# Moving the routing of a mixture into the attention in front of it

**Profile.** How to read it: one execution, slowest core, us unless ns; L and a number is a source line. 1 busy time by engine, 2 the same in 40 slices (tenths; PEclk the granted TensorE clock), 3 DMA queues, 4 the chain that set the end, 5 groups by cost and what they waited for, 6 DMA issues and landing times. The chain is left out here.

```text
span 3003.3 us, 64777 instructions
## 1 busy us (share of the span) xinstructions
PE 2604.1 (87%) x19821; PEld 2191.2 (73%) x19821; DVE 1955.4 (65%) x6103; ACT 1548.2 (52%) x4636; POOL 915.2 (30%) x820
## 2 busy tenths in 40 slices
PE   6984985799996699999967599999999998799996
PEld 4662553566664699999955489999999988467774
DVE  5667323688784688878863567777777788345544
ACT  5875221799995555555562344454444544223332
POOL 2111785211101422222225511111111145436664
PEclk8996755799998799999979799999999999899998
DMA  6003555999401111110024433233323243847767
GB/s 195 2 2 131 90 93 121 309 365 339 152 2 46 63 36 54 36 53 30 34 78 146 172 101 101 86 105 105 102 82 105 78 135 130 330 100 118 114 114 158
DMA packets 241444, 346.39 MB, mean 115 GB/s; under 512 B 30592, under 2 KB 208312, under 8 KB 238112
## 3 DMA queue, kind: packets, MB, share of 16 engines
q1 hardware_dynamic: 202208, 282.08, 29.1%
q0 software_dynamic: 38976, 61.11, 11.1%
HBM read 108.56 MB, written 150.64 MB: 86 GB/s over the span
## 5 line engine op out<-in xcount | busy, mean ns | idle before, releaser
L666 PE MATMUL bank<-norm_t_high,w 128*128 128x256 f32 (+1 forms) x2176 | 446.3, 287 | 8.3 <-DVE w L865 8.3
L830 ACT ACTIVATE probs<-bank,neg_max 128x256 f32<-128x256 f32 (+1 forms) x512 | 224.9, 444 | 406.2 <-DVE inv L946 397.0
L666 PEld LDWEIGHTS bank<-norm_t_high,w 128*128 128x128 f32 x2176 | 362.9, 194 | 9.0 <-issue 9.0
L1269 ACT ACTIVATE probs<-neg_scores,bound 128x256 f32<-128x256 f32 (+1 forms) x768 | 366.9, 486 | 2.9 <-DVE bound L1340 2.4
L666 PE MATMUL bank<-norm_t_low,w 128*128 128x256 f32 (+1 forms) x1088 | 309.7, 285 | 0.0
L1340 DVE CUSTOM_DVE_ANT_0 neg_scores<-bank,table 128x256 f32<-128x256 f32 (+1 forms) x768 | 261.6, 397 | 62.5 <-PE bank L1181 62.5
L981 POOL TENSOR_TENSOR summed<-turned 128x512 f32<-128x512 f32 x64 | 82.5, 1288 | 611.8 <-DVE turned L897 602.0
L3017 POOL DMA_INDIRECT sums<-norm_ffn x127 | 197.3, 1554 | 158.5 <-ACT norm_ffn L2914 119.1
L726 PE MATMUL bank<-k,q 128*128 128x256 f32 (+1 forms) x1536 | 245.4, 296 | 0.0
L952 DVE SCALAR_TENSOR_TENSOR x_sb<-bank,inv,x_sb 128x256 f32<-128x256 f32 (+1 forms) x512 | 224.3, 480 | 29.1 <-DVE inv L946 19.0
L838 ACT ACTIVATE probs_t<-bank 128x384 fp32r<-128x384 f32 (+1 forms) x256 | 139.7, 546 | 198.4 <-PE bank L736 198.1
(11 more groups left out here) (439 smaller groups left out, 6032.5 us busy)
## 6 DMA issues: line engine op xcount, KB each, us to landing
rows<-blank SPq DMA_DIRECT2D x1, 77976.0 KB, 241.1
z<-norm_t_high SPq DMA_DIRECT2D x96, 256.0 KB, 2.5
z<-norm_t_low SPq DMA_DIRECT2D x96, 256.0 KB, 2.5
norm_ffn<-rows SPq DMA_DIRECT2D x127, 152.0 KB, 2.6
weights<-in_experts SPq DMA_DIRECT2D x1, 17024.0 KB, 49.2
q_turned<-halves SPq DMA_DIRECT2D x256, 64.0 KB, 2.0
k_turned<-halves SPq DMA_DIRECT2D x256, 64.0 KB, 2.0
rows<-in_attention SPq DMA_DIRECT2D x7, 1280.0 KB, 6.4
```

The source lines that it names most:

```text
L666: ins = nc.tensor.matmul(out, stationary(a), moving(c), start=(kt == 0 and m == 0), stop=(kt == n - 1 and m == 2))
L830: ins = nc.scalar.activation(probs[j % 2][:, t, 0:width], s_bank[j % 2][:, score_columns(causal, t)], ACT.Exp, bias=neg_max[j % 2][:, t:t ...
L1269: ins = nc.scalar.activation(probs[q % 2][g][:, t, 0:width], neg_scores[g][:, t, 0:width], ACT.Exp, bias=bound[q % 2][:, g, t:t + 1], scal ...
```

**Timings so far.**

| | us |
|---|---|
| median of 3 runs | 3007.59 |
| lowest, highest | 3005.07, 3009.72 |
| the profiled execution | 3005.12 |
| its span in the trace | 3003.3 |
| PE, DVE, ACT, POOL busy in the whole span | 2604.1, 1955.4, 1548.2, 915.2 |
| first attention, from about 26 to 228 | 202 |
| norm and routing of the first mixture, 232 to 299 | 67 |
| its expert loop and the sums after it, 299 to 530 | 231 |

**Computes.**

```python
x = x + L0_attn(layernorm(x))
x = x + L0_ffn(layernorm(x))

def L0_ffn(x):                            # 2048 tokens, C = 256, E = 64, TOPK = 6, CAP = 128
    y_s, g_s = split(x @ w_shared_up)     # 256 -> 2 * 64
    shared = silu(g_s) * y_s @ w_shared_down
    scores = sigmoid(x @ w_gate)
    topk_idx = top_k(scores, 6)
    w = scores[topk_idx] / sum
    pos = rank of the token among those that chose the same expert
    x_disp[expert, pos] = x               # only where pos < 128
    h = silu(x_disp @ w_up[:, :, :32]) * (x_disp @ w_up[:, :, 32:])
    out_r = h @ w_down
    return shared + sum over the 6 experts of w * out_r (0 where pos >= 128)
```

**Change tried.** The norm, the routing and the writing of the rows of batches 0 to 5 go into the quads of the attention (`Places`), each batch some quads after its attention is done; batches 6 and 7 are routed at the head of the mixture's stage. A token's row (336 numbers: 256 of x, 64 gates, the token's number last) is scattered six times into an array in DRAM with a region for each expert, filled with blank rows beforehand; the loop then reads each expert's 128 rows with a plain DMA from SyncE. The sort by one-hot matrices, the table and the gathers are gone. The sigmoid is made from an exponential. The shared expert runs in front of the loop. The weights of the experts are loaded at the head of the mixture's stage in both. The constants of Places are `FIRST, PER_BATCH, EARLY = 7, 4, 6`: batch b has its statistics in quad 7 + 4b, its norm one quad later, its transposes and choice two, its ranks three and its scatters four to seven quads later.

The diff, cut to its core:

```diff
+                    if dispatch:
+                        dispatch.tensor_turn(pe, q - 1, [s_bank[g][:, P:2 * P] for g in range(4)])
...
+                        if dispatch and g == 3:
+                            dispatch.tensor_strip(pe, q, t_bank[1][:, NB:NB + P])
...
+                    if dispatch:
+                        dispatch.scalar_begin(act, q)
...
+                    if dispatch:
+                        dispatch.scalar_middle(act, q)
...
+                        if dispatch:
+                            dispatch.vector_turned(dve, q - 1, g, s_bank[g][:, P:2 * P])
...
+                    if dispatch and g == 3:
+                        dispatch.vector_strip(dve, q, t_bank[1][:, NB:NB + P])
...
+                    if dispatch:
+                        if dispatch.batch_at(q, dispatch.STATS) is not None:
+                            dve.wait_ge(y_added, dispatch.batch_at(q, dispatch.STATS) + 1)
+                        dispatch.vector_end(dve, q)
...
-                    keys(b)
+                if not dispatch:
+                    for b in range(B):
+                        keys(b)
+                    return
+                dispatch.pool_setup(pool)
+                keys(0)
+                for q in range(QUADS):
+                    b, n = place_of(q)
+                    if n == 0 and b + 1 < B:
+                        keys(b + 1)
+                    dispatch.pool_end(pool, q)
...
+def write_places(core, sp, scratch):
+    cfg = scratch.cfg
+    sp.dma_start(scratch.rows.rearrange("(e p) r -> p e r", p=ROOM)[0:P],
+                 core.blank_wide[:].rearrange("p (a r) -> p a r", a=1).to_broadcast([P, cfg.E, cfg.row]))\
+        .then_inc(scratch.blank_rows, 16)
     for s in scratch.sums:
...
+    FIRST, PER_BATCH, EARLY = 7, 4, 6
+    STATS, NORMED, TURNED, CHOSEN, RANKED, SENT = 0, 1, 2, 2, 3, 4
...
+    def batch_at(self, q, step):
+        b, rest = divmod(q - step - self.FIRST, self.PER_BATCH)
+        last = self.EARLY if step <= self.NORMED else self.EARLY - 1
+        return b if rest == 0 and 0 <= b <= last else None
...
+    def send(self, pool, b, first, end):
+        if b == 0 and first == 0:
+            pool.wait_ge(self.scratch.blank_rows, 16)
+        pool.wait_ge(self.row_ready, b + 1)
+        for n in range(first, end):
+            t, k = b * QT + n // self.cfg.top, n % self.cfg.top
+            self.nc.gpsimd.indirect_dma_start(self.scratch.rows, bass.IndirectOffsetOnAxis(self.slot[:, t, k:k + 1], 0),
+                                              self.rows[:, t, :], None).then_inc(self.sent, 16)
+    def pool_end(self, pool, q):
+        b = self.batch_at(q, self.STATS)
+        if b is not None:
+            self.rstd(pool, b)
+        for part in range(self.PER_BATCH):
+            b = self.batch_at(q, self.SENT + part)
+            if b is not None:
+                each = self.in_front if b == self.EARLY - 1 else QT * self.cfg.top // self.PER_BATCH
+                self.send(pool, b, part * each, (part + 1) * each)
+    def transposes(self, pe, b, targets):
+        pe.wait_ge(self.normed, b + 1)
...
+        for n, target in enumerate(targets):
+            t, kt = divmod(n, KT)
+            ins = self.nc.tensor.transpose(target, self.rows[:, b * QT + t, kt * P:(kt + 1) * P], self.core.ident[:])
+        return ins
+    def logits(self, pe, b, target):
+        pe.wait_ge(self.copied, b + 1)
+        for t in range(QT):
+            for kt in range(KT):
+                ins = self.nc.tensor.matmul(target[:, t * self.cfg.E:(t + 1) * self.cfg.E], self.norm_t[:, kt, (b * QT + t) * P:(b * QT + t + 1) * P],
+                                            self.router_w[:, kt, :], start=(kt == 0), stop=(kt == KT - 1), skip_group_check=True)
+        ins.then_inc(self.logits_done, 1)
+    def ranks(self, pe, b, target):
+        row = lambda t: t.rearrange("p t e -> p (t e)")
+        pe.wait_ge(self.chosen_ready, b + 1)
+        self.nc.tensor.matmul(target, self.earlier_bf[:], row(self.chosen_bf[:]), start=True, stop=False, skip_group_check=True)
+        self.nc.tensor.matmul(target, self.ones_bf[:], row(self.seen[:, b * QT:(b + 1) * QT, :]), start=False, stop=True, skip_group_check=True)\
+            .then_inc(self.ranks_done, 1)
...
+    def normalise(self, act, b):
+        core = self.core
+        act.wait_ge(self.shift_ready, b + 1)
+        for t in self.tiles(b):
+            ins = self.nc.scalar.activation(self.rows[:, t, 0:C], core.x[:, t, :], ACT.Identity, bias=core.shift[:, t:t + 1], scale=core.rstd[:, t:t + 1])
+        ins.then_inc(self.normed, 1)
+    def exponentials(self, act, b):
+        act.wait_ge(self.logits_read, b + 1)
+        need(act, self.row_ready, b)
+        self.nc.scalar.activation(self.exps[:], self.padded[:, :, 0:self.cfg.E], ACT.Exp, scale=-1.0).then_inc(self.exps_ready, 1)
...
+    def statistics(self, dve, b):
+        nc, core = self.nc, self.core
+        for t in self.tiles(b):
+            ins = nc.vector.bn_stats(core.stats[:, t, :], core.x[:, t, :])
+        ins.then_inc(self.stats_ready, 1)
+        dve.wait_ge(self.stats_ready, b + 1)
+        for t in self.tiles(b):
+            ins = nc.vector.bn_aggr(core.meanvar[:, t, :], core.stats[:, t, :])
+        ins.then_inc(self.meanvar_ready, 1)
...
+    def choose(self, dve, b):
+        nc, E, top = self.nc, self.cfg.E, self.cfg.top
+        dve.wait_ge(self.logits_read, b + 1)
+        for t in range(QT):
+            ins = nc.vector.max(self.best[:, t, :], self.padded[:, t, 0:E])
+        self.after(dve, ins)
+        self.after(dve, nc.vector.tensor_copy(self.best[:, :, top:8], self.padded[:, :, E:E + 8 - top]))
+        for t in range(QT):
+            ins = nc.vector.match_replace(self.left[:, t, :], self.best[:, t, :], self.padded[:, t, :], -BIG)
+        self.after(dve, ins)
+        need(dve, self.ranks_done, b)
+        nc.vector.tensor_tensor(self.chosen_bf[:], self.left[:, :, 0:E], self.padded[:, :, 0:E], ALU.not_equal)
+        self.after(dve, nc.vector.tensor_tensor(self.chosen[:], self.left[:, :, 0:E], self.padded[:, :, 0:E], ALU.not_equal))
+        for t in self.tiles(b):
+            ins = nc.vector.tensor_tensor(self.seen[:, t + 1, :], self.seen[:, t, :], self.chosen[:, t % QT, :], ALU.add)
+            if t == b * QT:
+                self.after(dve, ins)
+        ins.then_inc(self.chosen_ready, 1)
+    def read_ranks(self, dve, b, source):
+        dve.wait_ge(self.ranks_done, b + 1)
+        ranks = source.rearrange("p (t e) -> p t e", t=QT)
+        self.nc.vector.tensor_tensor(self.places[:], ranks, self.base[:].to_broadcast([P, QT, self.cfg.E]), ALU.add).then_inc(self.chain, 1)
+        self.count += 1
+    def finish(self, dve, b):
+        nc, cfg, E = self.nc, self.cfg, self.cfg.E
+        spread = self.inv[:].rearrange("p (t a) -> p t a", a=1).to_broadcast([P, QT, E])
+        dve.wait_ge(self.exps_ready, b + 1)
+        self.after(dve, nc.vector.tensor_scalar(self.exps[:], self.exps[:], 1.0, None, ALU.add))
+        nc.vector.tensor_tensor(self.places[:], self.places[:], self.chosen[:], ALU.mult).then_inc(self.chain, 1)
+        self.count += 1
+        self.after(dve, nc.vector.reciprocal(self.exps[:].rearrange("p t e -> p (t e)"), self.exps[:].rearrange("p t e -> p (t e)")))
+        for t in range(QT):
+            ins = nc.vector.max(self.slot_best[:, t, :], self.places[:, t, :])
+        ins.then_inc(self.chain, 1)
+        self.count += 1
+        self.after(dve, nc.vector.tensor_tensor(self.exps[:], self.chosen[:], self.exps[:], ALU.mult))
+        nc.vector.tensor_scalar(self.slot[:, b * QT:(b + 1) * QT, :], self.slot_best[:], -1.0, None, ALU.add).then_inc(self.chain, 1)
+        self.count += 1
+        self.after(dve, nc.vector.tensor_reduce(self.total[:], self.exps[:], AX.X, ALU.add))
+        self.after(dve, nc.vector.reciprocal(self.inv[:], self.total[:]))
+        nc.vector.tensor_tensor(self.rows[:, b * QT:(b + 1) * QT, C:C + E], self.exps[:], spread, ALU.mult).then_inc(self.row_ready, 1)
...
+                sp.dma_start(up_w[:], up_in).then_inc(weights_loaded, 16)
+                sp.dma_start(down_w[:], down_in).then_inc(weights_loaded, 16)
+                sp.wait_ge(places.sent, 16 * TILES * TOP)
+                for e in range(E):
+                    if e >= RING:
+                        sp.wait_ge(added[(e - RING) % SUMS], landed(e - RING))
+                    sp.dma_start(tile_rows[e % RING][:], scratch.rows[e * ROOM:e * ROOM + P, :]).then_inc(row_loaded[e % RING], 16)
...
+                first, second = LAST
+                pe.wait_ge(places.loaded, 16 * len(places.early_loads))
+                turn(first)
+                shared_up(0)
+                places.logits(pe, first, logits_of(first))
+                turn(second)
+                places.ranks(pe, first, ranks_of(first))
+                places.logits(pe, second, logits_of(second))
+                shared_up(1)
+                shared_down(0)
```

(153 more changed lines are left out.)

256 lines of the change are left out of this document (161 added, 95 removed).

**Effect.** New time over old: 0.9947, so faster.

| | before | after |
|---|---|---|
| median | 3004.78 us (10 runs) | 2990.14 us (10 runs) |
| lowest, highest | 2998.19, 3009.72 | 2978.09, 2995.11 |
| span of the profiled execution | 3003.3 | 2978.6 |
| last start of the attention's output scaling (out_t) | 222.0 | 247.8 |
| first product of the expert loop | 298.9 | 304.1 |

The ratio after to before is 0.9947, with a 95% interval of 0.9931 to 0.9963: 16 us faster, between 11 and 21. In the two traces the attention ends 26 us later, the way from there to the loop is 76.9 us before and 56.3 after, the loop takes 206.1 us and then 178.4. Little else moved: behind the last scatter-add the rest of the span is 2498.3 and 2496.1 us.

What follows compares the result with a forecast made beforehand. GpSimd was taken to bound the expert loop, on a serial chain of attention and mixture. Savings of 48 us (loop) and 15 us (front) less 26 us (attention) gave 37 us saved, 2970 us, range 2942 to 2996 us.

Steps and rivals of the forecast that it cites:

- The loop: bound by GpSimd before: Expert loop: GpSimd's scatter-add of 1.59 us and gather of 0.98 us, each after 0.30 us issue, make 3.17 us an expert.
- The loop: 48 us saved: Expert loop without gathers: 64 experts save about 55 us at the landing pace, counted as 48 us for a late clock rise.
- rise to full clock once GpSimd no longer holds it back: Expert loop: TensorE, about 2.8 us an expert at clock 0.50, was expected at full clock, though not from the first expert.
- the way to the other side: Slow case: loop at low clock, 2.8 us an expert (24 us saved), front saves 10, attention costs 42: 3016 us.
- The loop's floor: Expert loop without gathers: landings of scatter-adds into the same buffer set 2.2 to 2.3 us an expert.
- The stretch in front of the loop: Between attention and loop: 32 scatters left, 40 us, plus some 8 us, about 52 us instead of 67, saving 15 us.
- The attention: 26 us paid: Attention: 3.5 us a batch over seven batches, plus blank rows and larger set-up, cost 26 us.
- a window of 26 us a batch: Attention: one batch taken as 26 us, with TensorE busy 23.3, ScalarE 22.5 and VectorE 17.9 us.
- the 3.5 us that I added: Attention: cost per batch of added VectorE, ScalarE and TensorE work, in chains in which the next quad's scores wait.

**Why the prediction was right in direction and too large in size.**

The prediction was 2970 us, 37 us less than the kernel before; the measured median is 2990.14 us, 14.6 us less (ratio 0.9947, 0.9931 to 0.9963). The main cause of the measured gain is that GpSimd no longer gathers in the expert loop, and the main reason that it is small is that TensorE then became the limit of the loop, at half clock, while the attention pays 26 us for the routing. In one trace of each kernel: loop 27.7 us shorter (206.1 to 178.4), the stretch between attention and loop 20.6 us shorter (76.9 to 56.3), the attention's end 25.8 us later (222.0 to 247.8).

**The loop: bound by GpSimd before, right.** A gather and a scatter-add with their issue made 3.17 us an expert, and without the gathers GpSimd idled 1.17 us before each scatter-add and the pace was 2.73 us. The shared expert's new place explains little of it: put back into the loop, with all else as changed, it gave a loop of 173.6 us between the first and the last scatter-add, against 170.5 as changed and 197.9 before. No run put the gathers back alone.

**The loop: 48 us saved, wrong, and this is the step that failed.** I had taken from the end of the loop that landings allow 2.2 to 2.3 us, had seen that TensorE needs about 2.8 us an expert at the clock of 0.50, and wrote that the clock would "rise to full clock once GpSimd no longer holds it back". It did not: in two profiled executions TensorE was recorded as busy 40.00 of 40 us at a granted clock of 0.50, the pace was 2.7 us, and 28 us were saved instead of 48. That TensorE's own work is the limit was shown by leaving out half of the up product: the step went from 2.73 to 2.30 us at the head of the loop, and the mean pace from 2.71 to 2.42 us, at the same clock. That the clock is what is missing was shown by extra products in the loop: in one kernel 2.47 us an expert at 1.00 and 3.58 us at 0.50. With them the full clock held only for about 25 us, and the kernel took 3020.75 us. Why the clock stays at 0.50 in the changed loop, and why it fell again there, is open. So 2.8 us, which I had given as the way to the other side, was the likeliest case: the only clock that a row showed for this instruction stream without the shared expert was 0.50. The Trainium skill, TensorE: Matmul & The Clock Gate, Part 1, says that the default state is throttled and that activity releases the throttle. By that rule the gate should have opened in a loop in which TensorE is recorded as always busy; the trace does not agree as far as the profile's busy time is taken for activity, and the measurement decides.

**The loop's floor: slightly too low.** With half of the up product left out the landings of the scatter-adds, directly and through the reads that wait for them, set 2.42 us, and the pace was 2.47 at full clock with the extra products, where I had read 2.2 to 2.3 off the last scatter-adds of the kernel before, beside which no rows were being read. With that floor the saving at full clock would have been near 45 us (197.9 us before for 63 steps, 3.14 each, less 2.42), worked out and not run. By that estimate some 17 of the 20 us missing from the 48 are the clock and 3 the floor.

**The stretch in front of the loop: right.** I forecast 52 us, bound by 32 scatters at 1.26 us. It took 51.7 us from the attention's last addition at 252.4 us to the first product at 304.1, and the 32 scatters stood 1.26 us apart, 40.4 us in all, to the end. The saving was near 20 us, not 15, because I had compared with 67 us from the start of the norm's work at 232, and left out the 5.5 us between the attention's last addition, at 226.5, and that.

**The attention: 26 us paid, right as a sum, and mostly for the reason given.** A batch, from one copy of the weighted values to the next, went from 22.9 to 27.3 us. I had called a window of 26 us a batch, which it is not, so the busy times that I gave for a batch were some 13% too high; the 3.5 us that I added were a guess, 0.9 us too low. The reason held: ScalarE's wait for VectorE's bounds grew from 1.6 to 29.1 us over the attention, and with most of the routing left out of VectorE's queue a batch took 24.2 us, 3.1 of the added 4.4 us less. With all 96 scatters moved behind the attention a batch still took 27.2 us, so the scatters cost it no more than 0.1 us a batch.

**What is not explained.** The traces differ by 24.7 us and the medians by 14.6. The changed kernel ran from 2978.09 to 2995.11 us in ten runs, and its first profiled execution, 2980.4 us, is one of its quick ones. Part of the spread is in the attention: in five profiled executions whose attention is the same code the last out_t started at 247.8, 249.0, 252.6, 254.9 and 256.0 us. So the 26 us are those of the quickest; the middle one, against the one trace of the kernel before (222.0), gives 31 us. The mean granted clock from 52 to 234 us was 1.00 in the quickest of them and 0.94 in the slowest. What lets it dip was not tried.

**What to carry to other kernels.**

Taking the limiting engine's work away gives the distance to the next limit, and that one is to be read at the clock that the stage shows, not at the clock one hopes for: here 2.73 us at half clock, and not the 2.4 us of the next limit but one. Work that goes into a pipelined stage is priced by the queue that it stands in: 64 scatters on an idle GpSimd cost 0.1 us a batch and hid 77 us, while 17 short operations a batch in VectorE's queue cost 3.1 of the 4.4 us a batch that the attention grew by, because ScalarE, busy 22.5 of 26 us before the change, waits behind them.

**What the runs showed of the hardware.**

- TensorE can be recorded as busy without a gap and still be at half clock: in the changed loop (products of 64 to 256 columns with weight loads between) it was from 340 to 460 us, at a granted clock of 0.50. With the shared expert's products of 512 columns among them the clock was 0.98 from 340 to 380 us; with two bf16 products of 512 columns for each expert it was 1.00 from 320 to 340 us and then 0.50, though the instruction stream had not changed.
- What the full clock gives back is cut by the next limit: with the extra products TensorE's own step for an expert was 1.92 us at 1.00 and 3.58 us at 0.50, but the pace of the loop at 1.00 was 2.47 us, since some steps waited for landings and row reads.
- A scatter of 128 rows of 1344 bytes keeps GpSimd for 0.96 us (median of 96) and 0.30 us of issue, the same beside a busy attention (114 to 250 us) as in front of the loop. With SyncE issuing the plain DMAs that read the rows, GpSimd's timeline in the loop holds scatter-adds alone.
